# Graph layer and 30-step loop on eight cores: the first steps' transposes and products placed after the last weight products, and 17 warm-up products for 12

**Profiler page.** The page is one execution under the profiler, slowest core; times in us unless marked ns, Lnnn a source line. Parts: engine busy times, 40 slices in busy tenths (PEclk is TensorE's granted clock), DMA queues, the critical chain, the costliest instruction groups (busy, mean ns, idle before and its releaser), DMA issues.

```text
span 171.8 us, 3394 instructions; the slowest of 8 cores (169.2 to 171.8 us)
## 1 busy us (share of the span) xinstructions
PE 145.6 (85%) x1048; PEld 116.4 (68%) x1048; DVE 154.7 (90%) x507; ACT 132.2 (77%) x386; POOL 104.1 (61%) x193
## 2 busy tenths in 40 slices
PE   6499989958888888889988888888888888888881
PEld 2178878946777777777777777777677777777750
DVE  2499686779999999999999999999999999999992
ACT  3159133548999999999999999999999999999960
POOL 1203053337777777777777777777777777777761
PEclk9969999999999999999999999999999999999997
DMA  4891000000000000000000000000000000000002
GB/s 86 179 386 71 0 2 0 4 0 2 0 0 4 4 0 0 0 4 0 0 4 0 4 0 0 0 4 0 2 0 0 6 0 0 0 8 0 0 31 92
DMA packets 2708, 3.82 MB, mean 22 GB/s; under 512 B 385, under 2 KB 1538, under 8 KB 2690
## 3 DMA queue, kind: packets, MB, share of 16 engines
q1 hardware_dynamic: 2688, 3.61, 7.1%
q10 hardware_dynamic: 2, 0.00, 0.0%
HBM read 3.08 MB, written 0.52 MB: 21 GB/s over the span
## 4 chain that ended last, share of the span: by engine, by line
DVE 74%; PE 9%; issue 6%; POOL 3%; DMA 3%; ACT 1%; SPq 0%; POOLq 0%; DVEq 0%
DVE psum L616 29%; DVE stats L460 24%; DVE u L603 17%; PE psum L314 6%; DMA adj_in<-adj_t 3%; PE psum L324 2%; POOL rstd L261 2%; DVE var L622 1%; POOL rstd L274 1%; DVE h L528 1%; DVE x L511 1%; ACT tanh_out L413 1%; DVE st L460 1%; SPq L216 0%; DVE x L518 0%
## 5 line engine op out<-in xcount | busy, mean ns | idle before, releaser
L274 POOL TENSOR_TENSOR rstd<-var,minus_half 128x2 f32<-128x2 f32 x120 | 83.8, 698 | 39.8 <-DVE var L622 34.8
L346 PE MATMUL psum<-w,vT 128*128 128x128 f32 x480 | 77.0, 283 | 0.5 <-ACT vT L423 0.5
L346 PEld LDWEIGHTS psum<-w,vT 128*128 128x128 f32 x480 | 62.8, 191 | 5.2 <-ACT vT L423 1.0
L337 PE MATMUL psum<-consts,u 128*128 128x128 f32 x240 | 49.0, 287 | 17.8 <-DVE u L603 17.8
L616 DVE TENSOR_TENSOR psum<-psum,rstd 128x256 f32<-128x256 f32 x120 | 51.6, 430 | 0.9 <-POOL rstd L274 0.8
L460 DVE BATCH_NORM_STATS2 stats<-v 128x6 f32<-128x256 f32 x120 | 51.0, 425 | 1.0 <-ACT v L418 1.0
L418 ACT ACTIVATE v<-u 128x256 f32<-128x256 f32 x120 | 49.5, 413 | 2.6 <-DVE u L603 2.6
L423 ACT ACTIVATE vT<-psum 128x256 f32<-128x256 f32 x120 | 45.9, 382 | 7.1 <-PE psum L337 1.0
L413 ACT ACTIVATE tanh_out<-psum 128x256 f32<-128x256 f32 x116 | 44.2, 381 | 6.2 <-PE psum L355 5.3
L337 PEld LDWEIGHTS psum<-consts,u 128*128 128x128 f32 x240 | 27.0, 141 | 31.0 <-DVE u L603 30.6
L603 DVE SCALAR_TENSOR_TENSOR u<-tanh_out,psum 128x256 f32<-128x256 f32 x116 | 47.3, 408 | 0.1
(11 more groups left out here) (41 smaller groups left out, 61.3 us busy)
## 6 DMA issues: line engine op xcount, KB each, us to landing
adj_in<-adj_t SPq DMA_DIRECT2D x8, 256.0 KB, 7.3
x<-x SPq DMA_DIRECT2D x4, 128.0 KB, 5.6
out<-x SPq DMA_DIRECT2D x4, 128.0 KB, 1.9
wg<-gnn_weight SPq DMA_DIRECT2D x1, 256.0 KB, 7.4
consts<-columns SPq DMA_DIRECT2D x1, 193.0 KB, 7.4
bias<-part SPq DMA_DIRECT2D x3, 0.2 KB, 1.7
ffn_bias<-rows ACTq DMA_DIRECT2D x1, 0.5 KB
```

What stands on the lines that cost most here:

```text
L274: nc.gpsimd.tensor_tensor(rstd[:, c], var[:, c], minus_half[:, 0:TPC], ALU.pow)\
L337: last = nc.tensor.transpose(uT_ps[c][:, t, :], u[:, c, t, :], ident)
L346: last = nc.tensor.matmul(h_ps[c][:, t, :], vT[:, c, t, :], w2[:, :], start=(t == 0), stop=(t == TPC - 1))
```

**Starting point.**

- time, median of 3 runs: 173.85 us (173.64 to 175.55)
- the profiled execution's own time: 173.64 us
- its span, slowest core (core 4): 171.8 us
- spans of the 8 cores: 169.2 to 171.8 us
- PE busy: 145.6 us (85%)
- DVE busy: 154.7 us (90%)
- ACT busy: 132.2 us (77%)
- POOL busy: 104.1 us (61%)
- chain that ended last: DVE 74%, PE 9%, issue 6%, POOL 3%, DMA 3%
- mean of one 128x256: tanh, u, SiLU, statistics, scale: 381, 408, 413, 425, 430 ns
- mean of one 128x2 power on POOL in the loop: 698 ns

**Computes.**

```python
def step(h, _):                       # 30 times
    h = h + 0.01 * jnp.tanh(h)
    h = h * jax.nn.sigmoid(h)
    h = _layernorm(h, ln_w, ln_b)     # over 128 features
    h = jnp.einsum('bsc,dc->bsd', h, W) + b
    return (h, None)

# graph layer: x (16, 512, 128) f32, relation (16, 512, 512) int32, weight (4, 128, 128)
masks = (relation[None] == rel_ids[:, None, None, None]).astype(x.dtype)
h = jnp.einsum('rbnm,bmd->rbnd', masks, x)
y = jnp.einsum('rbnd,rdo->bno', h, weight) + bias

x = x + graph(_layernorm(x), adj, weight, bias)
x = x + scan(step, _layernorm(x), length=30)
```

**Patch.** TensorE: the transpose of chunk 0 moves behind all mask sums; the transpose of chunk 1, the products of chunks 0 and 1 and the bias of chunk 0 at step 0 are left to `run_scan`, behind the weight products of chunk 3. The warm-up has 17 products. ScalarE, VectorE and GpSimd have their first steps rearranged to suit: the transposed SiLU of chunks 0 and 1, the scale of chunk 0, and tanh and u of chunk 0 at step 1 come later. `DONE` follows.

```diff
 DONE = {
-    "tanh": (2, 1, 1, 0), "u": (2, 1, 1, 0), "silu": (1, 1, 1, 0), "stats": (1, 1, 1, 0), "var": (1, 1, 1, 0),
-    "rstd": (1, 1, 1, 0), "turn": (1, 1, 0, 0), "silu_T": (1, 1, 0, 0), "product": (1, 1, 0, 0),
-    "scale": (1, 1, 0, 0), "bias": (1, 0, 0, 0),
+    "tanh": (1, 1, 1, 0), "u": (1, 1, 1, 0), "silu": (1, 1, 1, 0), "stats": (1, 1, 1, 0), "var": (1, 1, 1, 0),
+    "rstd": (1, 1, 1, 0), "turn": (1, 0, 0, 0), "silu_T": (1, 0, 0, 0), "product": (0, 0, 0, 0),
+    "scale": (1, 1, 0, 0), "bias": (0, 0, 0, 0),
 }
...
-    WARM_UP = 12
+    WARM_UP = 17
...   # GpSimd
             graph_rstd2(1)
+            step_rstd(1, 0)
             graph_rstd2(2)
-            step_rstd(1, 0)
...   # TensorE
                 sum_masks(2, r, range(HALVES))
             for r in range(R):
                 times_weights(1, r)
-            step_turn(0, 0)
             sum_masks(3, 0, range(HALVES))
             for r in range(R):
                 times_weights(2, r)
-            step_product(0, 0)
             for r in range(1, R):
                 sum_masks(3, r, range(HALVES))
-            step_turn(1, 0)
-            step_bias(0, 0)
+            step_turn(0, 0)
             for r in range(R):
                 times_weights(3, r)
-            step_product(1, 0)
...   # ScalarE
             step_silu(0, 0)
-            step_silu_T(0, 0)
             copy_h(3, 0)
             step_tanh(1, 0)
             step_silu(1, 0)
             copy_h(3, 1)
             copy_h(3, 2)
+            copy_h(3, 3)
             step_tanh(2, 0)
-            copy_h(3, 3)
-            step_tanh(0, 1)
+            step_silu_T(0, 0)
             step_silu(2, 0)
-            step_silu_T(1, 0)
...   # VectorE
             normalise_h(1)
-            step_scale(0, 0)
-            add_x(2)
             step_u(1, 0)
             step_stats(1, 0)
             step_var(1, 0)
+            add_x(2)
             normalise_h(2)
             step_u(2, 0)
-            step_u(0, 1)
             step_stats(2, 0)
             add_x(3)
+            step_scale(0, 0)
             step_scale(1, 0)
             normalise_h(3)
```

**Outcome.** Run time went up by 1.6%.

The changed kernel took 176.31 us (median of 6 runs, 175.51 to 177.35) against 173.75 us for the kernel before on the same chips. The ratio is 1.0157, with a 95% interval of 1.0117 to 1.0197: 1.6% slower, some 2.7 us. All ratios are to the kernel before, run beside the kernel in question; its median went from 173.75 us here to 174.76 and 174.04 us in the experiments. The medians are over all executions, and the ratios leave out two slow ones, of 175.69 us (the old order with 17 warm-up products) and 175.25 us (the kernel before).

What follows compares the result with a forecast made beforehand. The prediction took VectorE to bound the loop once all four chunks run. It added 1.85 us for the new order's chain and took off 0.9 for the warm-up, giving 174.8 us, range 173.2 to 176.2.

Steps and rivals of the forecast that it cites:

- The chain of the new order: VectorE, from normalising chunk 1 to the first statistics of step 1: 11.0 us, ending at 40.05, 1.85 us late.
- adding chunk 2's sums up to GpSimd's power: Part of VectorE's forecast chain: x, its statistics, var and GpSimd's power, 1.70 us.
- the part forecast at 2.65 us: Part of VectorE's forecast chain: h, tanh, u, transposed SiLU, SiLU and statistics, 2.65 us.
- The warm-up: Before the mask products, five more products cut TensorE's idle time; slowest core gains 1.1 us at most, chance two in three.
- a nearly bare chain: VectorE takes chunk 1, then chunk 2, through their first operations with little work of other chunks to fill the waits.
- That chunk 3's earlier sums would not be used: Chunk 3's sums end about 2 us earlier on TensorE, but VectorE isn't there to use them.
- The strongest way to the other side: Every core gains the clock's 1.6 us and the new order, filling the waits, costs only 0.4 us: 172.6 us.

**Why the direction was foreseen and the size was not.**

The main cause of the measured 1.6% is shown: the new order leaves TensorE idle for 1.92, 1.29 and 1.36 us within 7 us at the start of the loop, and on six to eight of the eight cores its clock falls to half in there, for the first loop steps. With 18 products that nobody reads in those waits, and nothing else altered, the ratio to the kernel before went from 1.0157 to 1.0012, so the fallen clock costs about 1.4% (0.9 to 2.0% by the intervals). The rest is the order itself, 0.9%, and the warm-up gives 0.8% back. The forecast was 174.8 us, slightly slower, with "within 1%" as the likeliest outcome (0.57) and slower by over 1% at 0.34; the latter came about.

- **The chain of the new order (forecast +1.85 us).** The step held. Where the clock stayed up, the stretch from VectorE's normalisation of chunk 1 to its first statistics of step 1 took 10.83 us for 9.14, where 11.0 was forecast, and the loss once the loop was steady was 1.70 us. Inside it two terms were off and made each other up: adding chunk 2's sums up to GpSimd's power took 1.90 us for 1.70, and the part forecast at 2.65 us took 2.34, as the transposed SiLU that was summed there was not in the chain. With the product of chunk 1 put ahead of the bias of chunk 0, 0.75 us of it came back (forecast as a wait in the chain: 0.88). With chunk 2's sums also added in the wait for tanh, 1.36 us more came back, which is more than the 0.95 us that were left.
- **The warm-up (forecast: 1.1 us at most, 0.9 in the sum).** The mechanism held: over one profiled execution of each of six kernels with 17 warm-up products, none of 48 cores had the fall in the mask sums; with 12 products it was one of eight in the old order and five of eight in the new. With 17 warm-up products in the old order the kernel took 173.11 us for 174.76, 0.78% less, about 1.4 us. The interval runs from 0.7 to 2.0 us, so that 0.9 was too low is likely and not shown. The way to it was unsafe: the fall cost core 4 about 1.3 us and not 1.6 (a core that began its mask sums 0.25 us later was 1.05 us ahead by chunk 1's normalisation), and one execution, in which one core had it, was taken to bound the gain at 1.1 us. In 19 executions of the kernel before up to four of the eight cores had a low mean clock (under 0.985), and in 17 of them the slowest core was one of these.
- **The step that failed: the clock was asked about at one place only.** The forecast looked for its fall before the mask sums and booked it as a gain; a fall in the loop was put at nothing, without a reason. The same chain that it summed for VectorE leaves TensorE, between three waits, with no more than a product and two transposes of a chunk, then a bias and a product, and "a nearly bare chain" was not carried over to TensorE's own idle time. The steps that follow then ran at half the clock: the product of chunk 1 took 1.11 us for 0.66, and VectorE waited 2.3 us in all for such products, for 0.9 on a core that kept its clock. With its other consequences that is 1.9 us on a core (15.48 us for 13.57 from chunk 1's normalisation to the scale of chunk 3 at step 0), missing from the sum. With it the forecast's own terms give 173.85 + 1.85 + 1.9 - 0.9 = 176.7 us, against 176.31 measured; without it they gave 174.8, and a range whose upper end, 176.2, lies just under the measured time.
- **That chunk 3's earlier sums would not be used.** This held. With the change VectorE adds them at 34.43 us on core 7, as the fixed order has it, when they had been ready for about 3 us.
- **The strongest way to the other side** was that the order costs only 0.4 us and every core gains the clock: the change as it stood did not get there. With the order mended at these two places and unread products in TensorE's waits a kernel took 172.10 us (for 174.04 on its chip), near the 172.6 named there; but that is another kernel, and its coming near is no merit of the forecast.

The Trainium skill, page "TensorE: Matmul & The Clock Gate", section "Part 1: The HAM clock gate", says that the throttled state is the default and that activity lifts it. The trace agrees: the only levels seen over a whole window were 1.00 and 0.50, and products without a reader held the clock at 1.00 where it had fallen. The page's section "Loop structure matters more than you think" shows the fall with a long wait for data ahead of each product; here it came, by measurement, with waits of under 2 us and little work around them.

**What to carry to other kernels.**

When work is moved on one engine, sum the waits on all of them, TensorE above all: here idle times of 1.9 and 1.3 us, with a few products between, halved its clock on six of eight cores just where a chain began to depend on it. A fall of the clock that shows on one core in one execution is a chance that each core has, and the slowest of eight sets the time; list the clock of every core over the executions before sizing it, and its course too, since a mean of 0.989 over the span hid 3.4 us at half the clock. Unread products in the waits tell an order's own cost apart from that of the clock, in one run.

**What the hardware showed beyond what was expected.**

- Idle time alone doesn't say whether the clock falls. With the change, cores 5 and 7 had the same idle times (1.92, 1.29 and 1.36 us), and one stayed at 1.00 while the other fell. In the old order with 17 warm-up products a core idled 2.52 us before its first mask product and kept 1.00; before the change core 4 idled 2.42 us and fell. In the loop of that old order one core of eight fell after a wait of 1.28 us. What sets it on one core and not on another was not settled.
- Once fallen, the clock stayed at half through full work: on core 7 with the change TensorE was busy without a gap from 38.55 us on, and the clock came back only at 41.9 us.
- In the first 4 us the profile grants a clock of 1.00, but on core 7 the weight loads of the warm-up products of 512 columns start 0.43 us apart there (3.01, 3.44, 3.86 us), while 13 of the same products behind the weight products took 3.13 us in all, 0.24 us each. In these traces the clock column didn't show the slower start; the distance of equal products did.
